# Cross-attention block: q projected two units ahead of its scores in place of three

### What does this kernel compute?

```python
xn = layernorm(x)
q = rmsnorm(xn @ Wq.T)                  # 32 heads, by head
k = rmsnorm(ctx @ Wk.T); v = ctx @ Wv.T # 8 heads, each serves 4 query heads
p = softmax(q @ k.T / sqrt(128) + mask)
x = x + (p @ v) @ Wo.T
y = layernorm(x)                        # then a dense layer, kept where
dots = softmax(y @ centroids.T / 0.1)   # some row and some cluster pass 0.01
out = x + where(query_sel & row_sel[assignments], y @ W.T + bias, 0)
```

### What was edited?

q is projected two units ahead instead of three. In the K and V stage two q tiles are projected instead of three; V of the last tile's first half takes the third one's place, V of its second half moves from unit 1 to unit 0, and q of unit 2 is projected in unit 0 and transposed by DMA. The DMA transpose issued in unit u is now that of q(u+1) instead of q(u+2). The last group projects in two units instead of one.

```diff
@@ SyncE
-                    turns_q = past(u, 1) and (not last_group or tt <= 1)
+                    turns_q = past(u, 1) and (not last_group or tt <= 2)
                     for h in range(R):
                         turn_probs(R * u + h, u, tt, h)
                         if h == 0 and turns_q:
-                            turn_q(u + 2, (tt + 2) % TT, tt % 2)
+                            turn_q(u + 1, (tt + 1) % TT, (tt + 1) % 2)
@@ TensorE
             k_turn(T - 2, 1)
-            first_q_proj(2)
+            v_proj(T - 1, 0)
             k_proj(T - 1, 1)
             k_turn(T - 1, 0)
 ...
-                    v = u + 3
-                    has_v = not last_group or tt == 0
+                    v = u + 2
+                    has_v = not last_group or tt <= 1
 ...
-                    if first_group and tt < 3:
+                    if first_group and tt < 2:
                         pe.wait_ge(q_lo, u + 1)
                     else:
                         pe.wait_ge(q_landed[tt], q_landings(g, tt))
                     for h in range(R):
                         scores(i, g, tt, h)
-                        if first_group and (tt, h) == (0, 0):
-                            first_q_turn(2)
                         if first_group and (tt, h) == (0, 1):
                             k_turn(T - 1, 1)
                         if first_group and (tt, h) == (0, 2):
-                            v_proj(T - 1, 0)
-                        if first_group and (tt, h) == (1, 1):
                             v_proj(T - 1, 1)
                         if h == 1 and has_v:
-                            q_proj(v, (tt + 3) % TT, g + 1 if tt else g, (parity + 1) % 2 if tt else parity)
+                            q_proj(v, (tt + 2) % TT, g + 1 if tt >= 2 else g, (parity + 1) % 2 if tt >= 2 else parity)
@@ VectorE
             k_norm(T - 1, 0)
-            first_q_sum(2)
-            first_q_norm(2)
+            v_low(T - 1, 0)
             k_sum(T - 1, 1)
 ...
                             k_low(T - 1, 0)
-                            first_q_low(2)
 ...
                         if first_group and (tt, h) == (0, 3):
-                            v_low(T - 1, 0)
-                        if first_group and (tt, h) == (1, 2):
                             v_low(T - 1, 1)
```

More of the change, by code:

```diff
@@ L221, in q_landings @@
         def q_landings(g, tt):
-            return 16 * (g + 1 if tt == 3 else g)
+            return 16 * (g + 1 if tt >= 2 else g)
         block = ctx.enter_context(nc.Block())
@@ L407, in q_proj @@
             def q_proj(v, tt, q, parity):
-                pe.wait_ge(q_normed, 3 if isinstance(v, int) and v == 3 else v - 1)
-                if isinstance(v, int) and v == 4:
-                    pe.wait_ge(q_lo, 3)
+                pe.wait_ge(q_normed, 2 if isinstance(v, int) and v <= 3 else v - 1)
+                if isinstance(v, int) and v == 3:
+                    pe.wait_ge(q_lo, 2)
                 for c in range(C):
@@ L414, in q_proj @@
                     for n, (a, b) in enumerate(PASSES):
-                        last = nc.tensor.matmul(Q_BANK[(tt + 1) % 2][:], xT[:, a, c, tt * P:(tt + 1) * P], w_parts[:, q_slot[parity], b, c],
+                        last = nc.tensor.matmul(Q_BANK[tt % 2][:], xT[:, a, c, tt * P:(tt + 1) * P], w_parts[:, q_slot[parity], b, c],
                                                 start=(c == 0 and n == 0), stop=(c == C - 1 and n == 2))
@@ L658, in _ @@
             k_part(T - 2, 1)
-            first_q_square(2)
+            v_part(T - 1, 0)
             for k in range(C):
@@ L675, in q_high @@
                 act.wait_ge(q_normed, v + 1)
-                if past(v, 5):
-                    act.wait_ge(q_landed[tt], q_landings(g, tt))
+                if past(v, 4):
+                    act.wait_ge(q_landed[(tt + 3) % TT], q_landings(g if tt else g - 1, (tt + 3) % TT))
                 nc.scalar.activation(q_parts[:, side, HI], normed[:, side], ACT.Copy,
@@ L710, in group @@
                         if h == 2 and has_v:
-                            q_square(v, Q_BANK[tt % 2], (tt + 1) % 2)
-                        if first_group and (tt, h) == (0, 0):
-                            first_q_part(2)
+                            q_square(v, Q_BANK[tt % 2], tt % 2)
                         if first_group and (tt, h) == (0, 1):
@@ L717, in group @@
                         if first_group and (tt, h) == (0, 2):
-                            v_part(T - 1, 0)
-                        if first_group and (tt, h) == (1, 1):
                             v_part(T - 1, 1)
                         if h == 0 and turns_q:
-                            q_high(v - 1, g, tt, tt % 2)
+                            q_high(v - 1, g, tt, (tt + 1) % 2)
                         if last_group and (tt, h) == (TT - 1, 2):
@@ L972, in group @@
                         if h == 2 and has_v:
-                            q_sum(v, (tt + 1) % 2)
+                            q_sum(v, tt % 2)
                         if h == 3 and past(u, 2):
@@ L981, in group @@
                         if first_group and (tt, h) == (0, 3):
-                            v_low(T - 1, 0)
-                        if first_group and (tt, h) == (1, 2):
                             v_low(T - 1, 1)
                         if h == 3 and has_v:
-                            q_norm(v, (tt + 1) % 2, Q_BANK[tt % 2])
+                            q_norm(v, tt % 2, Q_BANK[tt % 2])
                         if h == 1 and turns_q:
-                            q_low(v - 1, tt % 2)
+                            q_low(v - 1, (tt + 1) % 2)
                         if last_group:
@@ L1172, in _ @@
                 w_low(q_slot[0], WQ_STAGE, t - 1, wq_hi, t, wq_lo)
-            with pool.Fori(LN_TILES, T) as t:
+            with pool.Fori(LN_TILES, T - 1) as t:
                 inv_rms(0, k_ss, k_eps, k_rms, HALVES * t)
@@ L1176, in _ @@
                 inv_rms(1, k_ss, k_eps, k_rms, HALVES * t + 1)
+            inv_rms(0, k_ss, k_eps, k_rms, HALVES * (T - 1))
+            inv_rms(1, k_ss, k_eps, k_rms, HALVES * (T - 1) + 1)
             pool.wait_ge(ffn_loaded, 48)
@@ L1209, in group @@
                         if h == 2 and has_v:
-                            inv_rms((tt + 1) % 2, q_ss, q_eps, q_rms, v)
+                            inv_rms(tt % 2, q_ss, q_eps, q_rms, v)
                         q, k = q_piece(g, tt, h, first_group, last_group)
```

### What does the profiler show before the change?

How to read it: one execution, slowest core, us unless ns; L and a number is a source line. 1 busy time by engine, 2 the same in 40 slices (tenths; PEclk the granted TensorE clock), 3 DMA queues, 4 the chain that set the end, 5 groups by cost and what they waited for, 6 DMA issues and landing times.

```text
span 490.0 us, 8642 instructions
## 1 busy us (share of the span) xinstructions
PE 454.3 (93%) x2129; PEld 204.8 (42%) x2129; DVE 404.5 (83%) x970; ACT 261.5 (53%) x562; POOL 252.1 (51%) x326
## 2 busy tenths in 40 slices
PE   4799999998889999999999999999999999796994
PEld 1255555444334444444444444444444444333442
DVE  5976664467888999999889999989999989887687
ACT  1344453357555665666666566566665666643211
POOL 5733332236656565566666656656555665643110
PEclk9999999999989999999999999999999999988898
DMA  7961002003998998899979888888788896665302
GB/s 239 361 205 54 0 7 79 1 1 83 176 172 161 164 179 165 173 176 176 183 173 172 159 174 173 177 176 173 167 169 174 165 179 127 121 117 107 65 1 86
DMA packets 180518, 68.70 MB, mean 140 GB/s; under 512 B 167632, under 2 KB 167760, under 8 KB 180368
## 3 DMA queue, kind: packets, MB, share of 16 engines
q1 hardware_dynamic: 180496, 68.45, 66.5%
HBM read 26.22 MB, written 1.05 MB: 56 GB/s over the span
## 4 chain that ended last, share of the span: by engine, by line
DVE 37%; PE 25%; issue 21%; ACT 10%; POOL 3%; DMA 1%; DVEq 1%; ACTq 1%; POOLq 0%; SPq 0%
DVE stage L943 15%; DVE ring L938 9%; PE scores L324 7%; PE o_proj L460 4%; PE o_proj L324 4%; PE pv L324 3%; ACT stage L678 3%; ACT w_parts L600 3%; ACT attnT L690 3%; DVE w_parts L772 2%; DVE inv_total L931 2%; PE q_proj L324 2%; PE scores L428 2%; DVE acc L954 1%; DVE total L928 1%
## 5 line engine op out<-in xcount | busy, mean ns | idle before, releaser
L1190 POOL TENSOR_SCALAR stage<-ring,inv_total 128x512 f16<-128x512 f32 x128 | 96.7, 755 | 139.5 <-DVE inv_total L931 139.5
L683 ACT ACTIVATE ring<-ring,neg_max 128x512 f32<-128x512 f32 x128 | 92.3, 721 | 134.2 <-DVE neg_max L938 134.0
L943 DVE SCALAR_TENSOR_TENSOR stage<-ring,inv_total,stage 128x512 f16<-128x512 f32 x128 | 106.8, 834 | 14.1 <-POOL stage L1190 14.1
L428 PE MATMUL scores<-kT,qT 128*128 (+1 forms) x384 | 103.6, 381 | 2.1 <-DVE normed L792 2.1
L460 PE MATMUL o_proj<-w_parts,attnT 128*128 128x512 f16 x384 | 93.2, 395 | 10.4 <-DVE attnT L772 9.1
L938 DVE CUSTOM_DVE_ANT_0 ring<-scores,mask 128x512 f32<-128x512 f32 x128 | 88.0, 687 | 13.5 <-PE scores L428 8.8
L444 PE MATMUL pv<-ctx_mem,vals 128*128 128x512 f16 x384 | 93.0, 379 | 1.7 <-DMA ctx_mem<-stage 1.7
L1135 POOL TENSOR_TENSOR w_parts<-stage,w_parts 128x512 f16<-128x512 f32 (+1 forms) x68 | 78.7, 1157 | 1.0 <-issue 1.0
L460 PEld LDWEIGHTS o_proj<-w_parts,attnT 128*128 128x128 f16 x384 | 36.3, 101 | 66.6 <-DVE attnT L772 19.8
L428 PEld LDWEIGHTS scores<-kT,qT 128*128 128x128 f16 x384 | 37.6, 98 | 47.2 <-DVE normed L792 2.4
L444 PEld LDWEIGHTS pv<-ctx_mem,vals 128*128 (+1 forms) x384 | 37.4, 98 | 47.1 <-issue 2.4
(11 more groups left out here) (98 smaller groups left out, 503.1 us busy)
## 6 DMA issues: line engine op xcount, KB each, us to landing
stage<-in_wq SPq DMA_DIRECT2D x36, 256.0 KB, 3.6
stage<-in_wo SPq DMA_DIRECT2D x32, 256.0 KB, 3.7
stage<-in_wk SPq DMA_DIRECT2D x8, 256.0 KB, 6.2
ctx_mem<-stage SPq DMA_TRANSPOSE x128, 3.3
stage<-in_wv SPq DMA_DIRECT2D x4, 256.0 KB, 5.4
ring<-in_wv SPq DMA_DIRECT2D x4, 256.0 KB, 7.6
acc<-in_x SPq DMA_DIRECT2D x1, 1024.0 KB, 10.1
stage<-in_ctx SPq DMA_DIRECT2D x1, 1024.0 KB, 5.2
```

Source lines behind the costliest of these rows:

```text
L428: last = nc.tensor.matmul(S[h][:], qT[:, tt, a, h * P:(h + 1) * P], kT[:, s, b * TB:(b + 1) * TB, ds(g, 1), :].rearrange("p t o k -> p t ( ...
L683: nc.scalar.activation(ring[:, h], ring[:, h], ACT.Exp, bias=neg_max[:, h:h + 1], scale=-1.0, accum_out=total[:, h:h + 1]).then_inc(exp_re ...
L943: nc.vector.scalar_tensor_tensor(probs[:, h, LO], ring[:, h], inv_total[:, h:h + 1], probs[:, h, HI], ALU.mult, ALU.subtract).then_inc(p_l ...
L1190: nc.gpsimd.tensor_scalar(probs[:, h, HI], ring[:, h], inv_total[:, h:h + 1], 1.0, ALU.mult, ALU.mult).then_inc(p_hi, 1)
```

### What were the times without the change?

| what | before |
|---|---|
| profiled execution, time / span | 491.9 us / 490.0 us |
| TensorE (PE) busy | 454.3 us, 93% |
| VectorE (DVE) busy | 404.5 us, 83% |
| ScalarE (ACT) / GpSimd (POOL) busy | 53% / 51% |
| one unit in the middle, from its first scores (304.89) to those of the next (315.52) | 10.63 us |
| one sum of squares, VectorE (L788) | 681 ns |
| one q projection, 12 matmuls, in the middle (L415) | 2.75 us |
| first_q_low, VectorE, mean of 3 | 680 ns |
| mean granted TensorE clock | 0.983 |

### What did the forecast say?

The VectorE and GpSimd loop was taken to set the middle units at 10.63 us. The sum was 491.4 + 0.7 (late landings) - 0.8 (front) + 1.3 (last group) = 492.6 us, range 489.8 to 496.5.

### Faster or slower?

New time over old: 1.0139, so slower.

| | before | after |
|---|---|---|
| time, median | 491.27 us (4 runs, 490.75 to 491.83) | 498.58 us (4 runs, 497.70 to 499.70) |
| ratio to before, 95% interval | | 1.0139 [1.0115, 1.0162] |
| span of the profiled execution | 490.0 us | 496.1 us |
| VectorE busy | 404.5 us | 398.9 us |
| mean granted TensorE clock | 0.983 | 0.982 |

The kernel became slower by 7.3 us, in the profiled executions by 6.1 us.

A forecast was written before the change was run, and what follows sets the result against it.

The forecast's parts named there:

- The step that failed: Middle units: TensorE waits about 1.0 us for q, 0.50 us of idle time covers most lateness, period stays 10.63 us.
- the loop to keep its period: Middle 28 units: the VectorE and GpSimd loop sets the time and stays at 10.63 us a unit.
- The landing: Middle unit: the q transpose issued at 302.77 lands 3.1 us later, at 305.9, for scores at 304.89.
- The slack: Middle unit: VectorE's 0.50 us wait for GpSimd covers most of the lateness at the fourth head.
- The allowance of 0.7 us for late landings: Middle units: 0.7 us added in total for late q landings, the slowest taking 4.7 us.
- The front: Units 0 and 1: VectorE loses first_q_low (0.68 us) and one V low part; 0.8 us taken as gain.
- The warning in the prediction: Unit 1: TensorE loses a projection and already idles there, so slow matmuls may take back the rest of the gain.
- the low clock of the kernel before: Unit 1: TensorE's clock put at 0.92 there before the change.
- The last group: Last group: VectorE limits, 17.31 us busy of 20 against TensorE's 15.62; net cost 1.3 us.
- 2.0 us of VectorE passes: Last group: one more sum, scaling and split of q, three passes of about 0.68 us, cost 2.0 us.
- 0.7 us from the output projection: Last group: extra q projection fills 3.22 us idle before the 4.45 us low-clock output projection, giving back about 0.7 us.
- The rival: All units: q landing later than VectorE's slack in every unit gives the other extreme; no time or chance of its own.

The follow-up runs named there:

- the execution with the later issue: Kernel before the change, with the q transpose issued a head later, about 2.9 us; 493.07 us beside 492.66, ratio 1.0003.
- The 2.7 us pair: Changed kernel with twelve matmuls in unit 1's gap (ratio 1.0096), against changed kernel with V of the last half tile in unit 1 again (1.0145).

### Why was the prediction wrong?

It forecast 492.6 us (489.8 to 496.5), slower by a little; the kernel took 498.58 us, slower by 7.3 us and outside the range.

**The main cause.** q is transposed by a DMA that is issued in the unit ahead of its scores, and with two units of lead it lands after TensorE wants it. TensorE then waits, and the lateness comes round again: fourth scores, VectorE's passes, SyncE's issue, landing, next scores. That loop took 21.54 us for two units in the kernel after, where the units of before took 2 x 10.64 us. The 24 middle units grew from 255.31 to 259.86 us, 4.55 of the 6.1 us between the two profiled spans. About 2.1 us of it is the loop's own length: 20 units of 10.74 us in place of 10.64. The other 2.5 us came behind two transposes that took 4.2 us to land in place of 3.1, each of which lengthened two units by 0.5 to 0.8 us. With scores that read the q of the unit before, and all else as in the changed kernel (its output is then that of other q rows), the 24 units took 255.91 us, although three of its transposes took 4.2 to 4.8 us, and the ratio fell from 1.0139 to 1.0056.

That the loop costs the time, and not the wait as such, is shown by the changed kernel with the q transpose issued 0.6 us earlier and twelve idle matmuls ahead of the first value product, which kept the clock up. By the sum the loop is then 20.9 us (an estimate, 21.5 less 0.6), shorter than two units of 10.64. TensorE still waited for q 12 times from 170 to 420 us, as often as in the changed kernel (3.5 us in total against 6.3), but VectorE waited for scores only 0.6 us against 12.1, and the units took 10.67 us.

**The step that failed.** The prediction said that TensorE would wait about 1.0 us at a unit's first scores, that the slack covers most of it, and that it expected "the loop to keep its period", with 0.7 us added for late landings. The landing was right: 3.1 us from issue, as the trace shows. The slack was right too, 0.50 us of VectorE's wait for GpSimd. What was missed is that the wait makes a new loop, which could have been added up from the timeline of the kernel before:

```profile
304.34 0.69 DVE L938 CUSTOM_DVE_ANT_0 ring<-scores,mask 128x512 f32<-128x512 f32 x1
...
304.89 0.81 PE L428 MATMUL scores<-kT,qT 128*128 x3
...
313.41 1.23 SPq L288 DMA_TRANSPOSE qT<-stage  x1
313.57 0.81 PE L428 MATMUL scores<-kT,qT 128*128 x3
...
314.22 1.46 PE L444 MATMUL pv<-ctx_mem,vals 128*128 128x512 f16 x6
```

From a unit's first scores (304.89) to the end of its fourth (314.22) it is 9.3 us. From VectorE's pass over a unit's fourth scores (304.34) to the landing of the transpose issued at 313.41, plus 3.1, it is about 12.2 us. Together that is 21.5 us for two units, 10.75 each, more than 10.63. The prediction asked only whether each head's scores would come ahead of VectorE. It put nothing for the loop's length, which measured 2.1 us. The allowance of 0.7 us for late landings measured 2.5 us: this loop has no slack left to take them, so one of 4.22 us made TensorE wait 1.51 us, and the two intervals between issues behind it are 11.42 and 11.17 us. Before, landings of 4.1 and 4.7 us left units of 10.68 and 10.63 us behind them.

**The front.** Expected was a gain of 0.8 us; the first middle units came 0.55 us later. The warning in the prediction, that slow matmuls may take the gain back, was the right mechanism and was sized too low. It also placed the low clock of the kernel before (0.92 from 130 to 140 us) in unit 1: the clock was 1.00 up to 138 us, and the fall came in unit 2, behind a wait of 2.32 us for VectorE. One block of 12 matmuls had left the units ahead of the first value product, so that TensorE waited 4.21 us in place of 1.65, and the granted clock was 0.50 for some 10 us (0.50 from 128 to 136 us, 0.71 and 0.73 in the 2 us on either side). In the changed kernel with the q transpose issued first, twelve idle matmuls in that gap kept the clock at 1.00 from 120 to 140 us and took the ratio from 1.0130 to 1.0049. In the changed kernel itself the same filling went from 1.0139 to 1.0096, with overlapping intervals. How much of the 7.3 us the clock took in the changed kernel is therefore not settled. At the front, filled and unfilled gaps are 2.3 and 2.7 us apart in pairs of profiles that both show a low clock from 112 to 116 us as well, and only 0.15 us apart when the unfilled one is the changed kernel's own profile, which does not show it. The 2.7 us pair also differs in the place of one V projection.

The Trainium skill, "TensorE: Matmul & The Clock Gate", section "Wait — 56ns, not 53.3ns?", gives 426.7 ns from start to start for matmuls of 512 columns at the lower clock and 215.7 ns at the higher. The trace of the changed kernel agrees to within 2%: three scores at 132.45 took 1.26 us until the next matmul (420 ns each), and three at full clock 0.65 us (217 ns).

**The last group.** Expected were 1.3 us, made of 2.0 us of VectorE passes less 0.7 us from the output projection; the profiled pair shows 1.0 us (70.3 to 71.3 us). The agreement may be luck: the same work took 73.0 us where scores read the q of the unit before, and 70.1 us with the twelve matmuls alone, where the clock stayed higher. The output projection at the lower clock did not go away, as assumed; it moved a unit later. Before it was 4.45 us behind 3.22 us of idle time, after it is this row of the timeline:

```profile
445.05 4.05 PE L460 MATMUL o_proj<-w_parts,attnT 128*128 128x512 f16 x12 [2.98 <-DVE attnT L764]
```

**The rival.** The prediction named as the other extreme that q lands later than VectorE's slack in every unit, and gave it no time of its own. That is nearly what happened: from 170 to 420 us VectorE waited for scores 23 times and TensorE for q 12 times, in about every second unit. From the loop's 21.5 us it would have been 491.4 + 3 + 1.3, about 496, and the late landings and the clock explain the rest of the way only in part: the profiles account for 6.1 us, the medians differ by 7.3, and the last 1.2 us are in no profile.

### What carries over to other kernels?

When a change shortens the lead of a transfer, compare its landing with the need, and if it comes late, add up the whole loop that the wait closes, over as many units as it takes to come round. If its length divided by the units is more than the old period, it is the new one, and slack elsewhere does not lower it. If it is less, the wait may stay in the trace and cost next to nothing, as with the earlier issue (3.5 us of waits, units of 10.67 us). Then look at what is left of that difference for a transfer that lands late: two landings of 4.2 us in place of 3.1 cost 2.5 us here. In the kernel before, a q transpose 3 us later cost nothing (ratio 1.0003); with one unit less of lead, 0.6 us decided whether the loop or the old period rules, 10.74 or 10.67 us a unit. Work that leaves a stretch in which TensorE waits anyway is not free either: look at what the granted clock does behind the longer gap.

### What did the runs show of the hardware?

The granted clock fell to half around gaps of 4.21 to 4.84 us ahead of the first value product, in the changed kernel and three variants, and stayed at full with 1.65 to 1.78 us in the same place. In between, the gap alone does not decide: in unit 2 the kernel before lost the clock behind 2.32 us and kept it behind 2.31 us in the execution with the later issue, and an output projection of the last group ran in 4.05 us behind 2.98 us in the changed kernel and in 2.76 us behind 3.02 us with the twelve matmuls. Run times follow the clock loosely: of the 12 runs with the twelve matmuls and the q transpose first, two with a mean clock of 0.993 took 491.64 and 491.77 us and two with 0.979 took 496.84 and 496.52 us, the same program, but the slowest, 497.32 us, had 0.983.

In the changed kernel the DMA transposes of q landed 3.1 us after issue in the median and 4.2 us at most, both times with a weight transfer issued 1.6 us behind; in the experiments the slowest took 5.0 us. The Trainium skill, "DMA: Bandwidth & Descriptors", section "Issuing engines are not separate DMA queues", says that transfers started by different engines run on the same 16 DMA engines and interleave. That fits the late landings, but other transposes with a weight transfer as close behind (issued at 296.02, the transfer at 297.59) landed in 3.1 us, and no run here shows what singled the late ones out.
